# Where products and normalisation of an attention octet stand, in the first eight of 24 slots

## The chip, the core and the metric

The kernel runs on one core of a Trainium2 chip. The metric is the device time of one execution in microseconds (us). Of the engines, TensorE (PE in the profile; its weight loads are PEld) multiplies matrices, VectorE (DVE) and ScalarE (ACT) work on tiles, GpSimd (POOL) does small elementwise work, and SyncE (SP) issues most DMAs. Each engine runs its own instructions in the order in which they are written, and waits at semaphores for the others.

## The reference

Four sequences of 1024 rows and 256 features pass through two transformer layers. Layer norms are modulated by a conditioning vector; there are 16 heads of 16 features. Cut to what matters:

```
x = x + proj(softmax(q k^T / 4) v)            # 77 context keys, layer 0
h = ada_ln(x);  q, k, v = rope(h @ qkv_W)
x = x + g_msa * (softmax(mask(q k^T / 4)) v @ attn_out_W)   # self-attention
h = ada_ln(x)
x = x + g_x * (softmax(q kc^T / 4) vc @ co_W)               # 77 context keys, layer 1
h = ada_ln(x)
x = x + g_mlp * (gelu(h @ mlp_W1 + b1) @ mlp_W2 + b2)
```

The mask of the self-attention leaves, with the inputs of this case, one tile of 128 keys. The kernel finds that at run time and takes a branch for it; the change lies in this branch.

## The kernel before, in words

**Slots and octets.** The work is cut into half sequences of 512 rows. Each half passes through three attentions (layer 0, self-attention, layer 1), so there are 24 attentions, each a *slot*. The list `order` (L1816) says which half and which attention a slot is: slots 0 to 3, 6 and 7 have 77 context keys, slots 4 and 5 are self-attention with 128 keys; of the first eight only slot 7 belongs to layer 1. A slot has four *octets* o = 0 to 3, each for 256 rows and eight heads. Below, 5.1 is the second octet of slot 5.

**Steps of an octet.** `max_scores` (L1028, matmuls at L1055, and L1050 for the mask) computes scores with the rows on the partitions, into PSUM banks 0 to 3. `reduce` (L1067, VectorE, L1070) takes each row's maximum from them. `parts` (L1075, GpSimd) splits the maxima into three bfloat16 parts, `MaxTurn` (L1168, TensorE L1177, ScalarE L1183) turns these into a row. `scores` (L1089, matmuls at L1106, L1112, L1116) computes the scores again with the keys on the partitions, less the maximum, into the same banks 0 to 3. `exps` (L1121, ScalarE L1128) takes their exponentials, two instructions for an octet. `products` (L1134, matmuls at L1147) multiplies the exponentials by the values into bank 4. `normalise` (L1152, VectorE, L1157 to L1165) turns the outcome back and divides it: two transposes, a reciprocal and a product.

**Banks 0 to 3 are shared.** `scores` waits until the maximum step three octets ahead of it is reduced; a maximum step waits for the exponentials of the octet before whose scores stood in the banks. The maximum steps run three ahead: with the octet o of slot n goes the maximum step of octet o + 3 (`step_in`, L1832).

**Pieces.** All other work is cut into pieces: `Project` (L1187, TensorE L1203, VectorE L1215) multiplies a slot's heads by the output weights and adds to the residual, two for a slot, one for each 256 rows; `NormStats` (L1250 to L1257), `NormCenter` (L1277) and `NormTurn` (TensorE L1308, ScalarE L1319) make a norm; `Query` (L1339, L1345) and `RopeQuery` (also VectorE L1362 to L1366, GpSimd L1371) the queries; others the context's keys and values, the gates, and from slot 8 on the MLP (`Up`, `Down`). They use PSUM banks 5 to 7 in turn (`take`, L983). A written plan, `plan[n][at]` (L1820), has eight places for each slot, two for an octet: place 2o is the even one and 2o + 1 the odd one. `put` fills the plan; for slot 8 and later a loop (L1990 on) fills the places up with MLP pieces.

**Order before.** TensorE runs, for each octet, scores; products of the octet before; pieces of the even place; the maximum step; pieces of the odd place. VectorE runs normalisation of the octet before; pieces of the even place; the reduction; pieces of the odd place. ScalarE runs exponentials and then both places' pieces. The first Project of a slot stands at place 5 (odd, third octet), the second at place 2 of the next slot (even, second octet). A slot's first MaxTurn stands at place 6 of the slot before, its second at place 2.

Of the kernel before, what the change touches and what calls it, by code (L numbers as in the profile page):

```python
# [70 lines left out]
def build(nc, a, out):  # L71
    ctx = ExitStack()
    with ctx:
# [1748 lines left out]
        attends, slot_of, cross_count = [], {}, 0  # L1822
        for n, (b, u, layer) in enumerate(order):
# [5 lines left out]
            attends.append(Attend(n, b, u, layer, q))  # L1829
            slot_of[b, u, layer] = n  # L1830

        def step_in(octet):  # L1832

            n, k = (octet + 3) // 4, (octet + 3) % 4
            return (attends[n], k) if n < N else (None, k)

        def put(n, at, *pieces):
            plan[n][at].extend(pieces)
# [19 lines left out]
            return norm, to.q_pieces  # L1858

        for n in range(N):  # L1860
            put(n, 5, attends[n].outs[0])
            put(n + 1, 2 if n + 1 < N else 0, attends[n].outs[1])

        def project_out(b, u, layer):
            n = slot_of[b, u, layer]
            return n, attends[n].outs
# [72 lines left out]
        for b in range(B):  # L1939
            for u in range(2):  # L1940
                n = slot_of[b, u, 0]
                cross_norm(b, u)
            for u in range(2):
                n = slot_of[b, u, 0]
# [10 lines left out]
            n = slot_of[b, 0, None] - 1  # L1955
# [9 lines left out]
        for b in range(B):  # L1965
            for u in range(2):
                n, outs = project_out(b, u, 1)
# [191 lines left out]
        with nc.If(n_tiles < 2):  # L2159
            with nc.Block() as block:  # L2160
                @block.tensor
                def _(pe):
                    for piece in begin:
                        piece.pe(pe)
                    for k in range(3):
                        attends[0].max_scores(pe, k)
                        for piece in beside[k]:
                            piece.pe(pe)
                    for n, attend in enumerate(attends):
                        for o in range(4):  # L2170
                            attend.scores(pe, o)
                            if o:
                                attend.products(pe, o - 1)
                            elif n:
                                attends[n - 1].products(pe, 3)
                            for piece in plan[n][2 * o]:
                                piece.pe(pe)
                            of, k = step_in(4 * n + o)
                            if of is not None:
                                of.max_scores(pe, k)  # L2180
                            for piece in plan[n][2 * o + 1]:
                                piece.pe(pe)
                    attends[N - 1].products(pe, 3)
                    for at in range(8):
                        for piece in plan[N][at]:
                            piece.pe(pe)
# [19 lines left out]
                @block.vector  # L2206
                def _(dve):
                    for piece in begin:
                        piece.dve(dve)
                    for k in range(3):  # L2210
                        attends[0].reduce(dve, k)
                        for piece in beside[k]:
                            piece.dve(dve)
                    for n, attend in enumerate(attends):
                        for o in range(4):
                            if o:
                                attend.normalise(dve, o - 1)
                            elif n:
                                attends[n - 1].normalise(dve, 3)
                            for piece in plan[n][2 * o]:  # L2220
                                piece.dve(dve)
                            of, k = step_in(4 * n + o)
                            if of is not None:
                                of.reduce(dve, k)
                            for piece in plan[n][2 * o + 1]:
                                piece.dve(dve)
                    attends[N - 1].normalise(dve, 3)
                    for at in range(8):
                        for piece in plan[N][at]:
                            piece.dve(dve)  # L2230
# [639 lines left out]
```

How the kernel before makes its waits and increments, by code:

```python
                @block.vector  # L250
                def _(dve):
                    for t in range(n_tiles):
                        last = nc.vector.bn_stats(stats[:, t, :], x_tiles(t))
                    last.then_inc(stats_ready.sem, 1)
                    dve.wait_ge(stats_ready.sem, st0 + 1)
                    for t in range(n_tiles):
                        last = nc.vector.bn_aggr(mean_var[:, t, :], stats[:, t, :])
                    last.then_inc(stats_ready.sem, 1)
                    dve.wait_ge(stats_ready.sem, st0 + 2)
                    nc.vector.tensor_scalar(var_eps[:, 0:n_tiles], mean_var[:, 0:n_tiles, 1], EPS, None,
                                            ALU.add).then_inc(var_ready.sem, 1)
                    dve.wait_ge(rstd_ready.sem, rs0 + 1)
                    for t in range(n_tiles):
                        nc.vector.tensor_scalar(ctx_hat[:, t, :], x_tiles(t), mean_var[:, t, 0:1],
                                                rstd[:, t:t + 1], ALU.subtract, ALU.mult)\
                            .then_inc(xhat_ready.sem, 1)
                    for g in range(n_groups):
                        dve.wait_ge(xT_transposed.sem, xt0 + 2 * g + 2)
                        nc.vector.tensor_scalar(dst[:, 1, g * group_cols:(g + 1) * group_cols],
                                                ps[:, 2 * g + 1, 0:group_cols], norm_scale(1, g),
                                                norm_shift(1, g), ALU.mult, ALU.add)\
```

## Time and profile before

| | us |
|---|---|
| median of 3 runs | 1004.88 (1001.48 to 1006.93) |
| profiled execution | 1002.02 |
| its span | 999.8 |
| PE busy | 896.2 (90%), 7940 instructions |
| DVE busy | 585.9 (59%) |
| ACT busy | 420.1 (42%) |
| POOL busy | 143.0 (14%) |

The span is the time from the first to the last instruction that the profile shows. A busy share is an average over the whole span. The granted clock is given as a share of the full 2.4 GHz. In the waits, "A <- B" is the time in which A's engine stood idle before A until B let it go on. In the timeline a row is a run of like instructions with its start, its length, and in brackets the idle time before it.

### The profile page before, as it was taken

The numbers are of one execution on the slowest core, as the hardware profiler recorded it, in microseconds if no ns is written. First come the engines' busy times: TensorE is split into PE (matmuls) and PEld (weight loads), VectorE is DVE, ScalarE is ACT, GpSimd is POOL, SyncE is SP. The second block draws the span as 40 slices with busy tenths as digits, with TensorE's granted clock in tenths as the row PEclk, the third lists the DMA queues.
The fourth block names the chain that finished last, engine by engine and source line by source line (L and its number), as shares of the span: only waits on it lengthen the run. The fifth ranks groups of instructions, "written<-read, shape, count | busy, mean of one in ns | idle before, by whom it ended". The sixth has DMA issues, their size and how long they took to land.

```text
span 999.8 us, 18802 instructions
## 1 busy us (share of the span) xinstructions
PE 896.2 (90%) x7940; PEld 533.4 (53%) x7941; DVE 585.9 (59%) x1216; ACT 420.1 (42%) x523; POOL 143.0 (14%) x267
## 2 busy tenths in 40 slices
PE   5699898887788899999998999999998999998976
PEld 3456555443455445655665455655654456646545
DVE  3455887764777757457588666557656566651110
ACT  1223433222343266267332766267422775381220
POOL 3201220110111102011122112001210002010010
PEclk9777999998999999999998999999999999999989
DMA  8350000000000000010010000000000000000000
GB/s 281 106 168 2 2 2 2 1 1 1 2 1 2 2 1 1 1 43 1 2 44 1 1 1 2 1 22 1 2 22 1 1 2 2 22 1 16 6 21 25
DMA packets 15389, 20.35 MB, mean 20 GB/s; under 512 B 857, under 2 KB 13379, under 8 KB 15299
## 3 DMA queue, kind: packets, MB, share of 16 engines
q1 hardware_dynamic: 15055, 19.01, 5.7%
q8 instruction: 66, 1.08, 0.4%
q14 instruction: 25, 0.20, 0.1%
q10 hardware_dynamic: 243, 0.07, 0.0%
HBM read 14.88 MB, written 4.19 MB: 19 GB/s over the span
## 4 chain that ended last, share of the span: by engine, by line
PE 74%; DVE 14%; ACT 4%; issue 3%; POOL 0%; DVEq 0%; ACTq 0%
PE ps L1802 11%; PE ps L1781 10%; PE ps L1112 9%; PE ps L1147 8%; PE ps L1203 8%; PE ps L1055 7%; PE ps L1339 7%; DVE neg_max L1070 6%; PE ps L1050 3%; ACT arena L1128 2%; PE ps L1116 2%; PE ps L1308 2%; PE ps L1106 2%; DVE arena L1157 1%; DVE tile_max L1250 1%
## 5 line engine op out<-in xcount | busy, mean ns | idle before, releaser
L1128 ACT ACTIVATE arena<-ps 77x1024 f32<-77x1024 f32 (+1 forms) x128 | 123.9, 1018 | 200.1 <-PE ps L1116 199.9
L1070 DVE TENSOR_REDUCE neg_max<-ps 128x16 f32<-128x1232 f32 (+1 forms) x96 | 165.1, 1720 | 66.8 <-PE ps L1055 66.0
L1157 DVE STREAM_TRANSPOSE arena<-ps 128x512 f32<-128x512 f32 x96 | 68.7, 715 | 153.9 <-PE ps L1147 153.6
L1781 PE MATMUL ps<-arena,w 128*128 128x512 f32 x256 | 122.9, 613 | 7.8 <-ACT arena L1319 7.5
L1802 PE MATMUL ps<-w_gated,arena 128*128 128x256 f32 x512 | 115.7, 382 | 5.0 <-ACT arena L1787 5.0
L1802 PEld LDWEIGHTS ps<-w_gated,arena 128*128 128x128 f32 x512 | 95.7, 190 | 25.1 <-issue 11.1
L1128 ACT ACTIVATE arena<-ps,key_bias 77x1024 f32<-77x1024 f32 x64 | 67.6, 1105 | 83.2 <-PE ps L1116 83.1
L1112 PE MATMUL ps<-arena,k_ctx_all 32*77 32x256 f32 x1024 | 80.9, 402 | 20.3 <-DVE neg_max L1070 19.3
L1319 ACT ACTIVATE arena<-ps,affine 128x512 f32<-128x512 f32 x64 | 46.3, 774 | 99.1 <-PE ps L1308 90.1
L1781 PEld LDWEIGHTS ps<-arena,w 128*128 128x128 f32 x256 | 46.0, 193 | 56.2 <-issue 48.7
L1810 DVE TENSOR_TENSOR arena<-arena,ps 128x256 f32<-128x256 f32 x32 | 13.5, 422 | 103.6 <-PE ps L1802 100.8
L1787 ACT ACTIVATE arena<-ps,vec 128x512 f32<-128x512 f32 x64 | 44.0, 687 | 67.7 <-PE ps L1781 67.5
L1147 PE MATMUL ps<-arena,va_ctx 77*32 77x256 f32 x1024 | 72.3, 402 | 0.0
L1081 POOL CAST arena<-neg_max 128x32 bf16<-128x32 f32 x48 | 10.3, 214 | 427.5 <-DVE neg_max L1070 427.5
L1203 PE MATMUL ps<-w_gated,arena 128*128 128x256 f32 x256 | 63.5, 391 | 5.3 <-DVE arena L1165 4.1
L1263 POOL TENSOR_TENSOR max_rest<-max_rest 128x4 f32<-128x4 f32 x33 | 33.5, 1016 | 230.7 <-DVE max_rest L1257 230.3
L1112 PEld LDWEIGHTS ps<-arena,k_ctx_all 32*77 32x77 f32 x1024 | 33.8, 145 | 56.4 <-issue 34.6
L1055 PE MATMUL ps<-k_ctx_all,arena 32*128 32x154 f32 x1024 | 54.1, 327 | 10.4 <-ACT arena L1128 8.7
L1055 PEld LDWEIGHTS ps<-k_ctx_all,arena 32*128 32x128 f32 x1024 | 38.6, 192 | 41.2 <-ACT arena L1128 22.3
L1277 DVE TENSOR_SCALAR arena<-arena,tile_max,max_rest 128x256 f32<-128x256 f32 x132 | 58.6, 506 | 2.3 <-POOL max_rest L1263 2.3
L1116 PE MATMUL ps<-arena,pick_max 32*77 32x256 bf16 (+1 forms) x768 | 58.0, 276 | 0.0
L1203 PEld LDWEIGHTS ps<-w_gated,arena 128*128 128x128 f32 x256 | 46.4, 191 | 15.5 <-DVE arena L1165 6.4
(158 smaller groups left out, 1252.5 us busy)
## 6 DMA issues: line engine op xcount, KB each, us to landing
out<-arena SPq DMA_DIRECT2D x8, 512.0 KB, 2.9
arena<-in_x SPq DMA_DIRECT2D x4, 512.0 KB, 4.1
arena<-in_x SPq DMA_DIRECT2D x2, 1024.0 KB, 7.0
w<-in_mlp_W SPq DMA_DIRECT2D x2, 1024.0 KB, 10.8
w_gated<-in_adaLN_W SPq DMA_DIRECT2D x1, 1536.0 KB, 12.6
arena<-in_mask SPq DMA_DIRECT2D x1, 1024.0 KB, 12.0
arena<-in_adaLN_W SPq DMA_DIRECT2D x1, 768.0 KB, 12.6
w_qkv<-in_qkv_W SPq DMA_DIRECT2D x1, 768.0 KB, 8.0
```

Of the source, the lines that this page charges most:

```text
L1055: last = nc.tensor.matmul(ps[:, i, t * width:(t + 1) * width], self.q[rows, m, at:at + P], self.key_rows(rows, m).rearrange("p s k -> p (s ...
L1070: nc.vector.tensor_reduce(peaks[:, self.n % 2, h, :, :, 2 * m:2 * m + 2], ps[:, 0:GROUPS, 0:4 * self.keys].rearrange("p i (t s k) -> p i t ...
L1112: nc.tensor.matmul(ps[0:self.keys, i, s * Q:(s + 1) * Q], self.key_rows(rows, m)[:, s, :], self.q[rows, m, cols], start=not self.own, stop ...
L1116: last = nc.tensor.matmul(ps[0:self.keys, i, s * Q:(s + 1) * Q], pick_max[rows, 2 * m + s, 0:self.keys], rows_1[rows, self.n % 2, cols], s ...
L1128: nc.scalar.activation(weights_e[0:self.keys, o % 2, 2 * pair:2 * pair + 2] .rearrange("p i s q -> p (i s q)"), ps[0:self.keys, 2 * pair:2 ...
L1147: last = nc.tensor.matmul(ps[32 * j:32 * j + 32, 4, s * Q:(s + 1) * Q], self.value(8 * m + 2 * j + s), weights_e[0:self.keys, o % 2, j, s, :],
L1157: nc.vector.transpose(out_t[:, o % 2], ps[:, 4, :]).then_inc(out_read.sem, 1)
L1203: last = nc.tensor.matmul(bank_of(self.unit)[:, r * D:(r + 1) * D], heads_out[:, of.n % 2, c, at:at + P], weights[:, c, :], start=(c == 0) ...
L1277: nc.vector.tensor_scalar(of.hat(t), of.x(t), mean_4[:, of.k % 4, t, 0:1], rstd_4[:, of.k % 4, t:t + 1], ALU.subtract, ALU.mult)\
L1339: last = nc.tensor.matmul(bank_of(self.unit), self.w[:, c, self.m * P:(self.m + 1) * P], self.norm.dst[:, c, :], start=(c == 0), stop=(c = ...
L1781: last = nc.tensor.matmul(bank_of(self.unit), w_1[:, c, self.f * P:(self.f + 1) * P], xT_mlp[:, c, :], start=(c == 0), stop=(c == C - 1))
L1802: last = nc.tensor.matmul(bank_of(self.unit)[:, 0:D], hidden_1[:, f, self.t * P:(self.t + 1) * P], w_gated[:, 2 * C + f, :], start=(f == 0 ...
```

## The change

In slots 0 to 7 (`n < FIRST_MLP`, which is 8: the slot after the first attention of layer 1), products of the octet before no longer stand right behind an octet's scores on TensorE, but behind the maximum step, ahead of the odd place's pieces. On VectorE, normalisation of the octet before stands behind the reduction, no longer ahead of the even place's pieces. The first Project of each of these slots goes from place 5 to place 6, behind the MaxTurn that stands there and ahead of the other pieces of that place. Slots 8 to 23 keep their order. The diff:

```diff
--- before.py
+++ after.py
@@ -1829,6 +1829,20 @@
             attends.append(Attend(n, b, u, layer, q))
             slot_of[b, u, layer] = n
 
+        FIRST_MLP = slot_of[0, 0, 1] + 1
+
+        def products_before(pe, n, o):
+            if o:
+                attends[n].products(pe, o - 1)
+            elif n:
+                attends[n - 1].products(pe, 3)
+
+        def normalise_before(dve, n, o):
+            if o:
+                attends[n].normalise(dve, o - 1)
+            elif n:
+                attends[n - 1].normalise(dve, 3)
+
         def step_in(octet):
 
             n, k = (octet + 3) // 4, (octet + 3) % 4
@@ -1858,7 +1872,7 @@
             return norm, to.q_pieces
 
         for n in range(N):
-            put(n, 5, attends[n].outs[0])
+            put(n, 6 if n < FIRST_MLP else 5, attends[n].outs[0])
             put(n + 1, 2 if n + 1 < N else 0, attends[n].outs[1])
 
         def project_out(b, u, layer):
@@ -2169,15 +2183,15 @@
                     for n, attend in enumerate(attends):
                         for o in range(4):
                             attend.scores(pe, o)
-                            if o:
-                                attend.products(pe, o - 1)
-                            elif n:
-                                attends[n - 1].products(pe, 3)
+                            if n >= FIRST_MLP:
+                                products_before(pe, n, o)
                             for piece in plan[n][2 * o]:
                                 piece.pe(pe)
                             of, k = step_in(4 * n + o)
                             if of is not None:
                                 of.max_scores(pe, k)
+                            if n < FIRST_MLP:
+                                products_before(pe, n, o)
                             for piece in plan[n][2 * o + 1]:
                                 piece.pe(pe)
                     attends[N - 1].products(pe, 3)
@@ -2213,15 +2227,15 @@
                             piece.dve(dve)
                     for n, attend in enumerate(attends):
                         for o in range(4):
-                            if o:
-                                attend.normalise(dve, o - 1)
-                            elif n:
-                                attends[n - 1].normalise(dve, 3)
+                            if n >= FIRST_MLP:
+                                normalise_before(dve, n, o)
                             for piece in plan[n][2 * o]:
                                 piece.dve(dve)
                             of, k = step_in(4 * n + o)
                             if of is not None:
                                 of.reduce(dve, k)
+                            if n < FIRST_MLP:
+                                normalise_before(dve, n, o)
                             for piece in plan[n][2 * o + 1]:
                                 piece.dve(dve)
                     attends[N - 1].normalise(dve, 3)
```

## Rows read from the trace of the kernel before

**Rows 1.** The page's head and its clock line, 40 slices of the span.

```profile
span 999.8 us, 18802 instructions
...
PEclk9777999998999999999998999999999999999989
```

**Rows 2.** Busy time by stretch, slots 0 to 7: stretch, length, engines (instructions), clock, DMA.

```profile
57.05:92.10 35.05, 34.51 (x317) 23.07 (x317) 20.79 (x61) 10.52 (x13) 5.24 (x10) 0.81 0.27 93
92.10:121.62 29.52, 26.40 (x286) 15.87 (x285) 23.53 (x67) 11.72 (x15) 6.34 (x11) 0.94 0.01 1
121.62:151.91 30.29, 26.86 (x301) 15.72 (x301) 23.83 (x48) 12.17 (x17) 5.46 (x11) 1.00 0.00 1
151.91:187.23 35.32, 32.91 (x312) 19.45 (x313) 25.28 (x44) 9.04 (x13) 4.46 (x10) 1.00 0.01 2
187.23:226.64 39.41, 29.45 (x321) 16.06 (x322) 24.80 (x51) 10.44 (x13) 5.23 (x10) 0.96 0.00 1
226.64:259.68 33.04, 26.27 (x297) 14.51 (x297) 18.30 (x35) 9.75 (x12) 2.88 (x9) 0.90 0.01 1
259.68:287.27 27.59, 22.46 (x268) 13.38 (x269) 20.37 (x48) 12.33 (x17) 3.88 (x10) 1.00 0.01 1
287.27:317.02 29.75, 25.44 (x272) 14.55 (x272) 19.93 (x40) 12.71 (x18) 4.13 (x10) 1.00 0.01 1
```

**Rows 3.** Waits, 58.4 to 318.4 us: engine, line, releaser, total us, times, longest.

```profile
PE ps L1106 <- DVE neg_max L1070: 14.4, 7, 3.5
...
PE ps L1112 <- DVE neg_max L1070: 10.0, 11, 1.9
...
PE ps L1055 <- ACT arena L1128: 6.6, 8, 1.2
```

**Rows 4.** Timeline, third and fourth octets of slot 6: start, us, engine, instruction, idle before.

```profile
275.15 0.67 PE L1112 MATMUL ps<-arena,k_ctx_all 32*77 32x256 f32 x8 [0.86 <-DVE neg_max L1070]
...
276.40 1.07 PE L1147 MATMUL ps<-arena,va_ctx 77*32 77x256 f32 x16
...
276.51 1.93 ACT L1128 ACTIVATE arena<-ps 77x1024 f32<-77x1024 f32 x2 [1.59 <-PE ps L1116]
...
277.40 1.09 PE L1308 MATMUL ps<-const,arena 128*128 128x128 f32 x8
...
278.49 0.81 PE L1055 MATMUL ps<-k_ctx_all,arena 32*128 32x154 f32 x16
...
279.04 0.45 DVE L1165 STREAM_TRANSPOSE arena<-arena 128x256 f32<-128x256 f32 x1
...
279.41 1.40 DVE L1070 TENSOR_REDUCE neg_max<-ps 128x16 f32<-128x1232 f32 x1
...
279.54 1.99 PE L1203 MATMUL ps<-w_p,arena 128*128 128x256 f32 x8 [0.24 <-DVE arena L1165]
...
284.81 0.81 PE L1055 MATMUL ps<-k_ctx_all,arena 32*128 32x154 f32 x16 [0.81 <-ACT arena L1128]
```

**Rows 5.** Groups by shape, 58.4 to 318.4: instruction, count, busy us, mean ns, idle.

```profile
L1070 DVE TENSOR_REDUCE neg_max<-ps 128x16 f32<-128x2048 f32 x8 | 18.3, 2290 | 11.5 <-PE ps L1055 11.5
```

**Rows 6.** Timeline, first octet of slot 6.

```profile
263.76 1.98 PE L1339 MATMUL ps<-arena,w_cq 128*128 128x512 f32 x4
...
265.74 0.17 DVE L1257 TENSOR_SCALAR max_rest<-tile_max 128x4 f32<-128x4 f32 x1
...
267.31 0.67 PE L1112 MATMUL ps<-arena,k_ctx_all 32*77 32x256 f32 x8 [1.57 <-DVE neg_max L1070]
```

**Rows 7.** Busy time by stretch, second octet of slot 5.

```profile
235.50:242.40 6.90, 6.25 (x52) 3.04 (x53) 1.36 (x3) 2.32 (x3) 0.93 (x4) 0.51 0.01 2
```

**Rows 8.** Timeline of TensorE, first mask products of three octets in slots 4 and 5.

```profile
206.75 0.63 PE L1106 MATMUL ps<-arena,ident_bf 64*64 64x512 bf16 x8 [3.51 <-DVE neg_max L1070]
...
226.64 0.63 PE L1106 MATMUL ps<-arena,ident_bf 64*64 64x512 bf16 x8 [2.51 <-DVE neg_max L1070]
...
236.16 1.07 PE L1106 MATMUL ps<-arena,ident_bf 64*64 64x512 bf16 x8 [2.41 <-DVE neg_max L1070]
```

## Prediction

> **What bounds the kernel now.** I read the page first, then the busy time by stretch, the waits, and last the timeline, octet by octet. The page [rows 1] shows a span of 999.8 us and 1002.02 us for the profiled execution (2.2 us lie around the span); the median of the runs shown is 1004.88. TensorE is busy for most of it, and its granted clock is low at the start alone. The change touches slots 0 to 7, from 57.05 to 317.02 us, whose lengths are in [rows 2]: 260.0 us, with TensorE busy for 224.3, so some 36 us of idle time is all that better order can win there. Behind that stretch nothing changes, so what is won or lost by 317 us is taken to reach the end undiminished.
>
> The waits of the stretch [rows 3] name two kinds of idle time. TensorE waits 24.4 us in 18 waits for the maximum reduction on VectorE before an octet's scores (L1106 and L1112), and 6.6 us in 8 waits for ScalarE's exponentials before a maximum step (L1055). Both come from the same four PSUM banks: scores, exponentials, maximum step, reduction and the next scores use them one after the other. An octet is therefore a ring with two gaps for TensorE. Gap A is behind the scores, while ScalarE works; gap B is behind the maximum step, while VectorE reduces. Work in a gap is free until the gap is full.
>
> The sizes come from slot 6 [rows 4]. From one start to the next, scores cost TensorE 1.25 us (275.15 to 276.40), products 1.00 (to 277.40), and a norm's eight transposes 1.09 (to 278.49). The exponentials end 1.36 + 1.93 = 3.29 us after the scores begin, so the maximum step can start 3.35 us after them. A Project took 1.99 us, 1.88 in a row with other work, after it had waited 0.24 us for the normalisation. The reduction begins 0.88 us after the maximum step at the earliest and takes 1.43 (2.29 in the octets with self-attention keys, [rows 5]), so the next scores start 2.46 us after the maximum step, or later if gap B has more work. The maximum step itself holds TensorE 0.74 us in front of gap B; a query takes 1.91 [rows 6]. In self-attention I use 1.85 for scores, 2.37 for the maximum step, 3.95 in place of 3.35 and 4.85 in place of 2.46.
>
> **The change part by part.** It adds and removes no instruction and no transfer. No DMA, SyncE or GpSimd queue is reordered. (a) Products, 1.00 us, go from gap A to gap B. (b) Normalisation, 1.95 us (from just behind the products' end at 277.47 to 279.49, the end of L1165 in [rows 4]), goes from before the reduction to behind it. (c) Each slot's first Project goes from gap B of the third octet to gap A of the fourth.
>
> Where gap A was full, (a) shortens it by up to 1.00; where gap B is full, it lengthens that. The products wait for exponentials that are long done, and end 1.8 us after the maximum step's start, ahead of the reduction's end at 2.31, so normalisation follows the reduction at once. Queued behind it on VectorE are the odd places' evictions, statistics, rope steps and centres; they come up to 1.95 us later, but no longer hold back a reduction. Octet 6.0 (slot 6, first octet) shows what (b) takes away: statistics stood behind normalisation until 265.9 us, the reduction waited for them, and TensorE idled 1.57 us [rows 6]. Now the statistics run during the scores, and the octet is limited by TensorE: 3.35 + 0.74 + 1.00 + 1.91 = 7.0 instead of 7.63.
>
> (c) adds the wait. Normalisation ends 1.95 us behind the reduction. TensorE comes to the Project 0.15 + 1.25 + 0.12 (a maximum turn) behind it, and stands 0.4 us. Behind the Project stand a query or context piece and the maximum step, and on VectorE its eviction stands before the reduction.
>
> Slot 6 in full: 6.0 gives 7.0. In 6.1, turn and Project fill gap A to 3.35, so 7.0 again, where it was 7.84. In 6.2 the reduction is no longer late: 3.35 + 2.46 = 5.8, was 6.31 (275.15 until the Project ends, in [rows 4]). In 6.3 gap A is 1.25 + 0.12 + 0.43 + 1.88 = 3.68, and gap B has products and transposes: 3.68 + 0.74 + 1.00 + 1.06 = 6.5, was 5.81. Together 26.3 against 27.59 [rows 2], so -1.3.
>
> The same four sums, with each slot's own pieces read from the timeline, give (now, then):
> Slot 0: 35.05, 35.7; both gaps are full and a Project waits 0.7 for its normalisation.
> Slot 1: 29.52, 29.0. Octet 1.2 gains 1.2, as the Project leaves, but 1.3 loses 1.7: turn, Project and query now stand in its gap A, 3.9 us beside 2.0 of exponentials.
> Slot 2: 30.29, 28.2. 2.0 has queries in both gaps: 3.35 + 0.74 + 1.00 + 1.9 = 7.0. 2.1 has mask turns in gap B: 3.35 + 0.74 + 1.00 + 1.15 = 6.25. 2.2 is 7.0 too and loses most (8.79 now), a Project in front of a rope query. 2.3 has gap A of 1.25 + 0.12 + 1.88 + 1.91 = 5.16 and then 2.8, 7.97, as now, when VectorE held it.
> Slot 3: 35.32, 35.6; gains of 0.5 and 0.8, losses of 0.4 in 3.0 (keys and values fill gap B) and 1.2 in 3.3.
> Slot 4: 39.41, 39.2; 4.1 is bound by VectorE's context mean either way, 4.2 gains 1.2, 4.3 loses 1.0.
> Slot 5: 33.04, 30.2, at the same clock. 5.0: 3.95 + 4.85 = 8.8, was 9.52. 5.1 at half clock: scores 3.44, turn and Project 2.42, then 2.4, 8.25, was 10.19, with products in gap A and nothing in gap B. 5.2: 3.95 + 2.46 = 6.4, was 6.91. 5.3: 3.95 + 0.74 + 1.00 + 1.06 = 6.75, was 6.42.
> Slot 7: 29.75, 29.35; its octets follow slot 6, with more in gap B.
> By place in the slot: first octets -1.5, second -4.5, third -9.0, fourth +8.6. At the seam to slot 8 normalisation of the last octet stands behind a rope step and costs 0.15. The order alone gives -6.3 us.
>
> Four octets then have a norm's transposes right before their next scores, and ScalarE's two evictions (1.45 us) hold the exponentials back 0.1 each: +0.4.
>
> **The clock.** In [rows 7] the granted clock is 0.51, the lower level of 1.2 GHz, from 235.5 to 242.4 us. Before it TensorE had idled 2.41 us in gap B; the mask products of the scores then took 1.07 us [rows 8], against 0.63 for the same eight at 206.75, where a 3.51 us wait has just ended (slot 4's clock of 0.96, [rows 2], holds a fall that followed it). Price of a fall: TensorE was busy 6.25 of those 6.9 us, so it loses at most 3.1 us, and nothing where another engine sets the end; I take 1.3, a little under the middle, since most gaps have slack. The gap of 2.41 becomes 1.4, as products move into it: this fall goes, -1.9 (its scores and Project; its products are counted above). The wait of 3.51 hardly shrinks, and its fall now comes onto the scores of 4.2, +1.5. The gaps behind the exponentials in 4.0, 5.2, 6.0 and 7.0 grow from about 1.0 (0.81 before 6.3's maximum step, [rows 4]) to 2.1 us, as nothing stands in them any more. Waits of 1.57 [rows 6] and 2.51 [rows 8] went without a fall and 2.41 had one, so I count half of the four: +2.6 (bounds 0 and 12.4). The Trainium skill, in "TensorE: Matmul & The Clock Gate", section "A second HAM failure mode: psum-queue depth-cycling", says that TensorE's short idle moments between groups of matmuls that pass through PSUM banks can make the clock fall again and again. By that rule all four gaps bring a fall; of its mechanism the trace shows the one above, and slots 6 and 7, at 1.00 with such gaps of 1 us, speak against the rule at that size.
>
> **Sum.** -6.3 + 0.4 - 1.9 + 1.5 + 2.6 = -3.7 us: 998.3 against the profiled 1002.02, and 1001.2 against the median of 1004.88.
>
> **The rivals.** Faster, at 997.5: the gaps of 2.1 us bring no fall, and the early fall on slot 1's first scores (its clock is 0.94 in [rows 2]) misses them as the work shifts, some 1.1. That is -6.3 + 0.4 - 1.9 + 1.5 - 1.1 = -7.4. For it: the clock of 1.00 in slots 6 and 7. Against it: their gaps double.
> No change, at 1005.6: the third octets keep only the Project's wait (8 times 0.24, about 2) of their 9.0, because statistics and centres, now behind normalisation, make the reduction late again, while the fourth octets lose their 8.6 in full: -1.5 - 4.5 - 2 + 8.6 + 0.15 = +0.7. For it: VectorE is busy 23.8 of 30.3 us in slot 2 and 23.5 of 29.5 in slot 1. Against it: in slots 5 to 7 it is idle for a quarter of the time or more.
> Slower, at 1012.9: all four longer gaps bring a fall at its full 3.1, and the one at 235.5 stays: -6.3 + 0.4 + 1.5 + 12.4 = +8.0. It is slower than before from the second full-price fall. For it: 2.41 us sufficed. Against it: it wants the worst phase each time.
> That the order does not change can be left out: it is written out for each engine.
>
> **How the numbers follow.** Forecast 0.40, faster rival 0.33, no change 0.17, slower rival 0.10. About 0.5% (5.0 us) is what a measurement of this kernel can tell from no change. Beyond it lie 0.85 of the faster rival and 0.3 of the forecast (it may be off by 2 us, and three runs spread over 5): 0.40. Slower by as much: 0.8 of the slow rival and a tenth of no change, 0.10. The rest, 0.50, is no change. The range goes from 994, the faster rival with a spread of 3 us, to 1007, which takes in no change and leaves out the slow rival.
>
> **What would show it.** In the profile after: TensorE's waits for the reduction (24.4 us) fall to under 15, while those for the exponentials (6.6) grow to over 10; VectorE's reduction starts 0.88 us behind the maximum step in 6.0 and 6.2; the first Project waits about 0.4 us for its normalisation in slots 0, 1 and 6; 1.3 is longer than now by 1 to 2 us; slots 2 and 5 lose most. It is wrong if slots 2, 5 and 6 don't shorten, if the clock over slots 4 to 7 falls below that of now, or if the time beyond 317 us changes by more than 2 us.

## The result and the profile after

The changed kernel takes 993.21 us (median of four runs, 992.0 to 994.8), beside 1003.18 us for the kernel before in the runs next to it (four runs, 1001.38 to 1006.93). The ratio is 0.9895, 95% interval 0.9868 to 0.9922. So it is 10.0 us faster where 3.7 were forecast, and it lies below the range. The profiled execution took 994.8 us. Head and clock line of its page:

```profile
span 992.6 us, 18802 instructions
...
PEclk7699999999999799999998999999999999999989
```

The busy time by stretch answers to [rows 2]; columns: stretch, length, then busy time and instructions of TensorE, weight loads, VectorE, ScalarE and GpSimd, granted clock, DMA share, GB/s.

```profile
55.99:88.04 32.05, 29.86 (x316) 21.20 (x317) 20.26 (x61) 10.40 (x13) 5.52 (x10) 0.95 0.35 117
88.04:117.51 29.47, 26.61 (x285) 16.01 (x285) 22.00 (x64) 11.09 (x14) 6.79 (x11) 0.94 0.01 1
117.51:145.47 27.96, 27.01 (x302) 15.47 (x301) 23.44 (x49) 11.21 (x15) 5.98 (x11) 1.00 0.01 1
145.47:180.58 35.11, 33.12 (x314) 19.28 (x313) 24.80 (x44) 10.37 (x15) 4.92 (x10) 1.00 0.01 2
180.58:220.22 39.64, 29.65 (x321) 16.55 (x322) 24.71 (x52) 10.33 (x13) 5.76 (x10) 0.96 0.00 1
220.22:248.49 28.27, 23.42 (x297) 13.22 (x297) 18.38 (x36) 8.96 (x11) 3.40 (x9) 1.00 0.00 1
248.49:276.34 27.85, 23.97 (x269) 13.76 (x268) 20.35 (x49) 12.12 (x16) 4.14 (x10) 0.94 0.01 1
276.34:305.54 29.20, 25.36 (x274) 14.22 (x273) 20.39 (x43) 13.24 (x18) 4.65 (x10) 1.00 0.01 1
```

The eight slots take 249.55 us in place of 259.97, and slot 0 begins 1.06 us earlier. Slot 8, whose own order is as before, gives 4.4 us back (42.83 us, 38.43 before; falls of the clock on 8.0 and 8.2). So the two profiled spans are 7.2 us apart, and the medians 10.0. Slot 5, at a clock of 0.90 before, now runs at 1.00, and slot 0 at 0.95, not 0.81; slot 6 is at 0.94, not 1.00.

TensorE's waits from 57.3 to 306.9 us, the same stretch as in [rows 3]; columns: engine, line, releaser, total us, times, longest.

```profile
PE ps L1106 <- DVE neg_max L1070: 10.7, 8, 3.3
PE ps L1055 <- ACT arena L1128: 10.7, 10, 2.2
...
PE ps L1112 <- DVE neg_max L1070: 2.8, 3, 1.6
```

For the reduction TensorE waits 13.5 us now (24.4 before), for the exponentials 10.7 (6.6): both as predicted (under 15, over 10). The timeline of slot 6 shows how; columns: start, us, engine, instruction, idle before.

```profile
251.86 1.17 PE L1055 MATMUL ps<-k_ctx_all,arena 32*128 32x154 f32 x16 [2.05 <-ACT arena L1128]
252.96 1.94 PE L1147 MATMUL ps<-arena 128*32 128x256 f32 x16
253.08 1.44 DVE L1070 TENSOR_REDUCE neg_max<-ps 128x16 f32<-128x1232 f32 x1 [1.28 <-PE ps L1055]
...
257.10 0.67 PE L1112 MATMUL ps<-arena,k_ctx_all 32*77 32x256 f32 x8
...
267.44 0.81 PE L1055 MATMUL ps<-k_ctx_all,arena 32*128 32x154 f32 x16 [1.00 <-ACT arena L1128]
268.18 1.07 PE L1147 MATMUL ps<-arena,va_ctx 77*32 77x256 f32 x16
268.31 1.44 DVE L1070 TENSOR_REDUCE neg_max<-ps 128x16 f32<-128x1232 f32 x1 [0.78 <-PE ps L1055]
269.67 0.70 DVE L1157 STREAM_TRANSPOSE arena<-ps 128x512 f32<-128x512 f32 x1
269.81 0.67 PE L1112 MATMUL ps<-arena,k_ctx_all 32*77 32x256 f32 x8 [0.56 <-DVE neg_max L1070]
...
271.29 0.29 PE L1177 MATMUL ps<-ident_bf,arena 128*128 128x128 bf16 x2 [0.16 <-POOL arena L1087]
271.66 1.59 PEld L1203 LDWEIGHTS ps<-w_p,arena 128*128 128x128 f32 x8 [0.25 <-DVE arena L1165]
271.66 1.99 PE L1203 MATMUL ps<-w_p,arena 128*128 128x256 f32 x8
```

In 6.2 (from 264.09) the reduction begins 0.87 us behind the maximum step and normalisation follows it directly, as predicted. An octet's scores wait for the reduction of the maximum step that stands just ahead of them, which is that of two octets further on, not three. In 6.0 (from 248.49) the gap behind the scores has grown to 2.05 us. After it the clock falls: the maximum step takes 1.17 us there and 0.81 in 6.2, the products 1.94 and 1.07, and the reduction begins 1.22 us behind the maximum step. Below, a *fall* is such a stretch at the lower level of 1.2 GHz. The waits that [rows 8] shows in slots 4 and 5 have become, in the profile after (4.2, 5.0 and 5.1):

```profile
200.10 0.63 PE L1106 MATMUL ps<-arena,ident_bf 64*64 64x512 bf16 x8 [3.30 <-DVE neg_max L1070]
...
220.22 0.63 PE L1106 MATMUL ps<-arena,ident_bf 64*64 64x512 bf16 x8 [1.50 <-DVE neg_max L1070]
229.03 0.63 PE L1106 MATMUL ps<-arena,ident_bf 64*64 64x512 bf16 x8 [1.41 <-DVE neg_max L1070]
```

2.51 has become 1.50, and 2.41 has become 1.41. No fall follows either of them.

### The profile page after: what moved, and what is told of

It reads as the page before. It is cut to its first block, busy times and chain, and to the rows that moved or that the text cites. A ratio compares the mean times of both kernels' runs of the same rounds, so it can differ in the third digit from the quotient of the medians.

```text
span 992.6 us, 18802 instructions
## 1 busy us (share of the span) xinstructions
PE 893.8 (90%) x7940; PEld 532.4 (54%) x7941; DVE 584.1 (59%) x1216; ACT 419.2 (42%) x523; POOL 146.5 (15%) x267
## 4 chain that ended last, share of the span: by engine, by line
PE 73%; DVE 13%; ACT 7%; issue 2%; POOL 0%; DVEq 0%; ACTq 0%
PE ps L1802 11%; PE ps L1781 10%; PE ps L1112 8%; PE ps L1055 8%; PE ps L1203 8%; PE ps L1339 8%; PE ps L1147 7%; DVE neg_max L1070 5%; ACT arena L1128 4%; PE ps L1050 3%; PE ps L1308 2%; PE ps L1116 2%; PE ps L1106 2%; DVE tile_max L1250 1%; DVE arena L1277 1%
## 5 line engine op out<-in xcount | busy, mean ns | idle before, releaser
L1810 DVE TENSOR_TENSOR arena<-arena,ps 128x256 f32<-128x256 f32 x32 | 13.5, 422 | 103.6 <-PE ps L1802 100.7
L1147 PE MATMUL ps<-arena,va_ctx 77*32 77x256 f32 x1024 | 70.2, 393 | 0.0
L1277 DVE TENSOR_SCALAR arena<-arena,tile_max,max_rest 128x256 f32<-128x256 f32 x132 | 58.4, 505 | 2.3 <-POOL max_rest L1263 2.3
L1116 PE MATMUL ps<-arena,pick_max 32*77 32x256 bf16 (+1 forms) x768 | 57.3, 275 | 0.0
## 6 DMA issues: line engine op xcount, KB each, us to landing
w<-in_mlp_W SPq DMA_DIRECT2D x2, 1024.0 KB, 10.7
```

Of the source, the lines that this page charges most:

```text
L1116: last = nc.tensor.matmul(ps[0:self.keys, i, s * Q:(s + 1) * Q], pick_max[rows, 2 * m + s, 0:self.keys], rows_1[rows, self.n % 2, cols], s ...
L1147: last = nc.tensor.matmul(ps[32 * j:32 * j + 32, 4, s * Q:(s + 1) * Q], self.value(8 * m + 2 * j + s), weights_e[0:self.keys, o % 2, j, s, :],
L1277: nc.vector.tensor_scalar(of.hat(t), of.x(t), mean_4[:, of.k % 4, t, 0:1], rstd_4[:, of.k % 4, t:t + 1], ALU.subtract, ALU.mult)\
```

## The experiments

Two theories stood against each other. One says that order alone brings the gain, so that octets get shorter and the clock takes little or gives little. The other says that a good part is the clock, because gaps that brought falls are gone. Unless said otherwise, each diff is against the changed kernel, and "the stretch" is from 1.1's start to 8.3's start, the part that the change reaches and where falls can be told from order.

**The three moves one by one.** e1 leaves products behind the scores, so (b) and (c) alone are done:

```diff
-                            if n >= FIRST_MLP:
-                                products_before(pe, n, o)
+                            products_before(pe, n, o)
...
-                            if n < FIRST_MLP:
-                                products_before(pe, n, o)
```

> Half of the change: VectorE normalises behind the reduction in slots 0 to 7 and the first Project stands at place 6, but TensorE keeps products right behind the scores (gap A). Theory 1 (each octet is a ring of two gaps, its length the larger of the waits and of TensorE's work in each gap; what the order gained is 6 us and the rest of the 10 us is TensorE's granted clock): slots 6 and 7, whose gap A behind the exponentials is empty in the first octets, get shorter than in the changed kernel, 25.4 and 26.8 us at full clock; slots 3 and 4, where products, turn, Project and another piece now stand together in gap A of the fourth octet, get longer, 36.0 and 40.5. In sum some 4.5 us faster than before, 998, 3 us either way for the clock. Rival (the gain is the normalisation that no longer stands ahead of the reduction, all 10 us of it): as fast as the changed kernel, 993.

Measured: 1015.83 us, ratio 1.0117 [1.0062, 1.0171]. A miss, and on the other side. The octets are shorter where that was expected (6.0 6.00 us, 7.0 6.18, 7.2 6.18), but 4.3 takes 13.04 and 1.3 9.99, and falls stand in slots 1, 4, 5 and 8. Octet 6.1 also stays at 7.84: an eviction and a centre stand ahead of its reduction, which the expectation overlooked. The stretch in one row, with the columns of the busy time above:

```profile
103.00:352.79 249.79, 210.87 (x2208) 121.65 (x2207) 173.10 (x362) 82.95 (x109) 41.46 (x82) 0.95 0.01 1
```

e2 does (a) alone, with normalisation ahead of the reduction on VectorE and the Project at place 5:

```diff
-            put(n, 6 if n < FIRST_MLP else 5, attends[n].outs[0])
+            put(n, 5, attends[n].outs[0])
...
-                            if n >= FIRST_MLP:
-                                normalise_before(dve, n, o)
+                            normalise_before(dve, n, o)
...
-                            if n < FIRST_MLP:
-                                normalise_before(dve, n, o)
```

> The other half alone: TensorE issues products behind the maximum step in slots 0 to 7, VectorE still normalises ahead of the reduction, and the first Project stays at place 5. Theory 1: the reduction now waits for products (1.07 us) and normalisation (1.95) behind the maximum step, so it starts 3.75 us after the maximum step's start and not 0.88; an octet with the 77 keys takes 3.35 + 5.33 = 8.7 us and more, one of self-attention 11.8. Some 6 us for each of the eight slots, 1050 us. Rival (products in gap B are the whole gain, as gap A gets shorter): faster than before, under 1000.

Measured: 1117.66 us, ratio 1.1115 [1.1048, 1.1182], far more than expected. Its waits (whole execution) and its stretch:

```profile
PE ps L1112 <- DVE neg_max L1070: 47.0, 22, 3.5
...
PE ps L1106 <- DVE neg_max L1070: 28.0, 11, 4.9
```

```profile
107.48:460.80 353.32, 256.57 (x2207) 145.00 (x2207) 170.93 (x358) 82.30 (x109) 37.74 (x82) 0.80 0.00 1
```

Products behind the maximum step hold normalisation, this holds the reduction, and the next scores wait for it. The clock of 0.80 adds to the damage: TensorE is busy for 256.57 us of the stretch with work that takes 205.55 in the kernel before (its row stands further down). The loss is 112 us where some 44 were expected.

e3 does (a) and (b) and leaves the Project at place 5:

```diff
-            put(n, 6 if n < FIRST_MLP else 5, attends[n].outs[0])
+            put(n, 5, attends[n].outs[0])
```

> The change without its third part: products and normalisation move, but each slot's first Project stays at place 5, behind the products that its normalisation waits for. Theory 1: it waits for the reduction (1.43) and normalisation (1.95) behind the maximum step, so the third octet gets 3.7 us longer (slot 6: 9.5 instead of 5.8), the fourth 0.3 to 2 shorter; in sum 18 us more than the changed kernel, 1011, slower than before. Rival (Project's place is a detail, since TensorE has other work there): within 3 us of the changed kernel, 993 to 996.

Measured: 1040.23 us, ratio 1.0351 [1.0293, 1.0409]. The place is as expected (third octets: 6.2 11.27 us, 7.2 13.84), the size is not. In 6.2:

```profile
303.21 0.45 DVE L1165 STREAM_TRANSPOSE arena<-arena 128x256 f32<-128x256 f32 x1
303.71 3.78 PE L1203 MATMUL ps<-w_p,arena 128*128 128x256 f32 x8 [2.41 <-DVE arena L1165]
307.42 1.15 PE L1112 MATMUL ps<-arena,k_ctx_all 32*77 32x256 f32 x8
```

The Project waits 2.41 us for normalisation, which is the wait expected, and then runs at half clock: 3.78 us, where it took 1.99 in [rows 4]. By the sums that the three expectations hold, the clock took as much as the order in each of these kernels, or more. None of the three was run with its gaps filled, so this split is argued and not shown.

**The same two kernels once more.** e4 is the kernel before, e8 the kernel after, without an edit, to see what repeats.

> The kernel before, unchanged, profiled once more. Theory 1: every octet that runs at full clock in both profiles has the same length within 0.1 us; the falls of the clock come at other places, above all before 100 us, and they make up all the difference of the two spans, some 2 to 4 us. Rival (the clock's falls follow from the order of the work alone): the falls come at the same octets, and the lengths of slots 0 and 5 repeat (35.05 and 33.04 us) within 0.3.

> The changed kernel, unchanged, once more, as the yardstick for the three others. Theory 1: octets at full clock repeat within 0.1 us; the falls come at partly other octets (in slot 0 above all, where the order is the same up to the third octet); median within 3 us of 993.2. Rival (falls belong to the order): the falls come at 71, 88, 201, 252, 310 and 324 us as in the first profile.

Measured: e4 1006.91 us (one run), e8 992.99 us, ratio 0.9881 [0.9843, 0.9919]. Octets that hold no fall repeat to 0.02 us. In slot 0 of the kernel before even the falls repeat (35.05 and 35.04 us), though e4's expectation had them move there above all. Elsewhere they don't: 4.2 of the kernel before took 10.20 us in the first profile and 10.96 in e4, 5.0 9.52 and 11.10, 5.1 10.19 and 8.91; 8.2 of the kernel after 13.16 and 10.46. The same octets as in [rows 8], in e4:

```profile
208.07 1.07 PE L1106 MATMUL ps<-arena,ident_bf 64*64 64x512 bf16 x8 [3.51 <-DVE neg_max L1070]
...
228.71 0.63 PE L1106 MATMUL ps<-arena,ident_bf 64*64 64x512 bf16 x8 [2.51 <-DVE neg_max L1070]
...
229.91 0.88 PE L1112 MATMUL ps<-arena 32*128 32x256 f32 x8
...
239.81 0.63 PE L1106 MATMUL ps<-arena,ident_bf 64*64 64x512 bf16 x8 [2.41 <-DVE neg_max L1070]
240.37 1.24 PE L1112 MATMUL ps<-arena 32*128 32x256 f32 x8
```

The waits are the same to 0.01 us, and the falls are not. Behind the wait of 2.51 us, 5.0 holds a fall in e4, which sets in 1.2 us after the wait, and none in the first profile. In 4.2 and 5.1 both profiles hold one, at different moments: in 5.1 on the mask products in [rows 8] and 0.56 us later in e4, in 4.2 the other way round (10.20 and 10.96 us, where e6, below, has 8.82 without). A gap makes a fall possible; whether it comes, and how long after the gap, differs by execution.

**Gaps filled.** e5 is the kernel after, e6 the kernel before, both with throw-away matmuls into the bank of products wherever TensorE stood long in slots 4 to 8 (extra work, nothing left out). The core of e5, without the two calls of `fill`, ahead of the even place's pieces and behind the maximum step; e6 has the same with its own places, and behind the maximum step alone:

```diff
+        FILL_A = {(4, 0): 3, (5, 2): 3, (6, 0): 3, (7, 0): 3}
+        FILL_B = {(4, 0): 2, (4, 1): 3, (4, 2): 2, (4, 3): 2, (5, 0): 2, (8, 1): 3}
+
+        def fill(pe, where, n, o, read):
+            halves = where.get((n, o), 0)
+            if halves:
+                pe.wait_ge(out_read.sem, 4 * n + o + read)
+            for _ in range(halves):
+                nc.tensor.matmul(ps[:, 4, 0:D], w_qkv[:, 0, 0:P], w_qkv[:, 0, 0:D], start=True, stop=True,
+                                 skip_group_check=True)
```

> The changed kernel with throw-away matmuls (128x256, some 0.49 us each, into the bank of products) in TensorE's longest idle gaps: three in gap A of octets 4.0, 5.2, 6.0 and 7.0, two or three in gap B of 4.0 to 4.3, 5.0 and 8.1. They add work and nothing to the output. Theory 1 (the order gains 6 us, as its octets say, and the rest is falls of the clock behind idle gaps): no fall between 180 and 335 us, every other octet as long as before the filling; 4.2 at 9.0, 6.0 at 7.0, 8.0 at 8.4, 8.2 at 10.5 us; 1 to 6 us faster than the changed kernel without them on the same chip, depending on the falls that one has; some 990. Rival (falls come of something else than idle gaps, and the filling is work like any other): as many falls, and 0 to 2 us slower than the changed kernel.

> The kernel before with the same kind of throw-away matmuls in its longest gaps: two to four in gap B of octets 4.0, 4.1, 4.3, 5.0, 5.1 and 8.1. Theory 1: no fall between 185 and 340 us, 5.1 at about 7.3 us in place of 10.2 or 8.9, slot 4 0.9 to 1.6 shorter; 3 to 5 us faster than before, 1001. The difference to the filled changed kernel is then the order's 6 us and what slot 0 does, 6 to 9. Rival (all 10 us come from the order): the difference between the two filled kernels stays 10 or more.

Measured: e5 990.98 us, ratio 0.9851 [0.9813, 0.9889]; e6 999.95 us, ratio 0.9947 [0.992, 0.9974]. Both times are as expected, and so are the falls but for one in e6. In the gap of 6.0 in e5:

```profile
252.91 1.56 PE L1854 MATMUL ps<-w_qkv 128*128 128x256 f32 x6
255.03 0.81 PE L1055 MATMUL ps<-k_ctx_all,arena 32*128 32x154 f32 x16 [0.56 <-ACT arena L1128]
```

The throw-away matmuls do not move the maximum step (3.37 us behind the scores' start at 251.66, as in the profile after), and it runs in 0.81 us; 6.0 takes 7.02 us in place of 8.61. So the gap brought the fall, and not the work behind it. The stretch in the kernel before, in e6, in the kernel after and in e5:

```profile
100.26:344.88 244.62, 205.55 (x2209) 119.21 (x2208) 172.72 (x358) 82.93 (x109) 37.84 (x82) 0.97 0.01 1
```

```profile
101.31:342.34 241.03, 210.35 (x2245) 124.52 (x2244) 172.70 (x358) 82.75 (x109) 37.66 (x82) 0.99 0.01 1
```

```profile
96.09:337.80 241.71, 209.24 (x2211) 120.74 (x2210) 172.38 (x360) 82.10 (x109) 40.38 (x79) 0.96 0.01 1
```

```profile
99.07:334.15 235.08, 215.14 (x2262) 125.76 (x2262) 172.18 (x360) 82.04 (x109) 40.64 (x79) 0.99 0.01 2
```

In e6 the one fall left in the stretch stands on 8.0 (9.90 us, 8.23 without), in e5 on 1.3 (9.36, 8.27 without). With the shortest length of each octet over the profiles of a kernel and its filled twin, the stretch is 239.33 us before and 233.96 after: **the order is worth 5.4 us there**. Filling wins 5.1 us for the kernel before (1005.08, the median of the runs beside it, to 999.95). For the kernel after it wins 2.0 by the medians (992.99 in e8 to 990.98) and 3.0 by the ratios (0.9881 and 0.9851). So the gaps of the new order cost some 2 to 3 us less than those of the old. All these ran side by side, but the intervals of the ratios reach 2.7 to 3.8 us to either side, so this difference is not clear of noise. Between the two filled kernels 9.0 us are left, of 12.1 between the unfilled ones beside them.

**Slot 0 apart.** e10 changes slot 0 alone, e11 slots 1 to 7 alone:

```diff
-        FIRST_MLP = slot_of[0, 0, 1] + 1
+        FIRST_MLP = 1
```

```diff
-            put(n, 6 if n < FIRST_MLP else 5, attends[n].outs[0])
+            put(n, 6 if 1 <= n < FIRST_MLP else 5, attends[n].outs[0])
...
-                            if n >= FIRST_MLP:
+                            if not 1 <= n < FIRST_MLP:
...
-                            if n < FIRST_MLP:
+                            if 1 <= n < FIRST_MLP:
```

> The change in slot 0 alone; slots 1 to 23 as before. Theory 1 (in slot 0 TensorE is busy all the time and it is the falls of the clock that the new order shifts): slot 0 and octet 1.0 together take 40 to 42.6 us instead of the 43.2 that all three profiles of the order before have; 1 to 3 us faster than before. Rival (the prediction's own sum: order only, a Project's wait for its normalisation): 0.7 us slower than before in these octets at the same falls, no change in the total.

> The change in slots 1 to 7 alone; slot 0 and slots 8 to 23 as before. Theory 1: slot 0 takes 35.05 us as before, with the same two falls of 6.8 us, and octets 1.1 to 7.3 take the lengths of the changed kernel at full clock, 5.6 us less than the order before: 995 to 997, 2 to 3 us slower than the changed kernel. Rival (slot 0 matters for nothing but its phase): as fast as the changed kernel, 993.

Measured: e10 1006.45 us, ratio 1.0004 [0.9971, 1.0036]; e11 995.0 us, ratio 0.9893 [0.9845, 0.9942]. Slot 0 with octet 1.0 behind it, in the kernel before, in e10, in the kernel after and in e11:

```profile
57.05:100.26 43.21, 42.67 (x388) 27.43 (x388) 25.41 (x79) 13.13 (x16) 5.24 (x10) 0.80 0.22 75
```

```profile
58.64:103.06 44.42, 42.90 (x388) 27.69 (x388) 24.98 (x79) 12.90 (x16) 5.49 (x10) 0.81 0.22 74
```

```profile
55.99:96.09 40.10, 37.91 (x388) 25.50 (x388) 23.87 (x76) 13.02 (x16) 6.20 (x13) 0.91 0.28 93
```

```profile
55.55:95.77 40.22, 37.87 (x388) 25.05 (x388) 23.96 (x76) 13.02 (x16) 5.93 (x13) 0.92 0.28 94
```

The length goes with the clock and not with the order. At about 0.80 the old order takes 43.2 us and the new one 44.4; at about 0.91 they take 40.2 and 40.1. The profile after is short in slot 0 by its clock, and e11 has that clock with the old order there. The theory that slot 0's gain belongs to the change there fell: e10 is as slow as the kernel before, and e11 by its ratio as fast as the whole change (0.9881 in e8, 0.9895 above), as its rival had it.

**A tighter order.** e7 puts products early or late by octet, whichever gave the shorter octet so far:

```diff
+        EARLY = {(2, 0), (2, 2), (3, 0), (3, 2), (6, 0), (7, 0), (7, 2), (7, 3)}
...
-                put(at, 6, to.q_pieces[0])
+                put(at, 7 if at == 4 else 6, to.q_pieces[0])
...
-                            if n >= FIRST_MLP:
+                            if n >= FIRST_MLP or (n, o) in EARLY:
...
-                            if n < FIRST_MLP:
+                            if n < FIRST_MLP and (n, o) not in EARLY:
```

> The changed kernel with products back behind the scores (gap A) in octets 2.0, 2.2, 3.0, 3.2, 6.0, 7.0, 7.2 and 7.3 alone, where gap A is empty enough and gap B full, and with slot 4's query moved from place 6 to place 7, out of the gap that it shared with a Project. Theory 1: these octets take the lengths that the two kernels with either order showed at full clock: 6.8, 6.5, 8.6, 8.2, 6.0, 6.2, 6.2 and 6.9, together 4.7 us less, and 4.3 takes 9.2 instead of 10.4; 987.5 in all, the clock's falls aside (2 to 4 us either way). Rival (an octet's length depends on its neighbours' order, since VectorE's queue carries delays over): half of that or less, 990 to 993.

Measured: 995.53 us, ratio 0.9886 [0.9843, 0.993]. The octets came out as summed (2.2 6.08 us, 6.0 6.02, 7.2 6.18), though 2.3 (8.34 for 7.73) and 3.3 (9.48 for 9.05) grew beside them. In the profile, falls on 4.0 (10.21, 8.81 without), 5.2 (7.05, 6.32 without), 8.0 (11.09) and 8.2 (13.29) took it back: the stretch takes 237.91 us, in e8 237.59. One of the six runs took 987.40 us, the theory's time; it has no profile. e9 is a like order with gaps filled, e12 has more of them filled:

```diff
+        EARLY = {(2, 2), (3, 0), (6, 0), (7, 0), (7, 2), (7, 3)}
-        FILL_A = {(3, 2): 2, (4, 0): 3, (5, 2): 3, (6, 0): 2, (7, 0): 2}
-        FILL_B = {(1, 2): 2, (4, 0): 2, (4, 1): 3, (4, 2): 2, (5, 0): 2, (8, 1): 4}
+        FILL_A = {(3, 2): 2, (4, 0): 3, (5, 2): 3, (6, 0): 2, (6, 2): 2, (7, 0): 2, (7, 2): 2, (7, 3): 2}
+        FILL_B = {(1, 2): 2, (4, 0): 2, (4, 1): 5, (4, 2): 2, (5, 0): 2, (8, 1): 4}
```

(The lines with a minus are those of e9, with a plus those of e12; `EARLY` is in both.)

> The order chosen octet by octet (products behind the scores in 2.2, 3.0, 6.0, 7.0, 7.2 and 7.3, behind the maximum step elsewhere in slots 0 to 7, slot 4's query at place 7) and throw-away matmuls in the idle gaps that are left, from 1.2 to 8.1. Theory 1 (octet lengths add up; what the order by octet lost in its own run was the clock, behind gaps in slots 3, 5, 7 and 8): octets as in the run by octet, 6.0 at 6.0, 7.0 at 6.2, 7.2 at 6.2, 4.3 at 9.2, and no fall from 110 to 330 us: 4 to 5 us less than the filled changed kernel, 986 to 987, the fastest of all. Rival (a tighter order loses what it gains by falls that filling does not stop): 990 to 993.

> As e9 (every octet in the order that was shorter at full clock, gaps filled with throw-away matmuls into banks of products), with fillers added in 6.2, 7.2, 7.3 and one more in 4.1, where e9's falls of the clock stood or may stand. Theory (falls follow the gaps just before them, and each filled gap takes its own fall away): octets at full clock as in e9, the falls at 4.2 (9.56 us in e9) and 6.3 (7.57) go to 8.8 and 6.5, the octets 1.1 to 8.3 take 241 to 242.5 us against 244.2, and the time is 986 to 988 us, ratio about 0.982. Rival (the falls move to the next gap that is left open, as in e7, so that filling a few more gaps only shifts them): 3 or more falls of 3.4 us remain in octets 1.1 to 8.3, at other places, these take 244 to 246 us, and the time is 990 to 991 us, ratio about 0.985.

Measured: e9 990.52 us, ratio 0.9838 [0.9792, 0.9885], a miss, with falls on 4.2 (9.56 us), 6.3 (7.57) and 8.0 (11.10). e12 987.46 us, ratio 0.9831 [0.9798, 0.9865]: the falls on 4.2 (now 8.81) and 6.3 (6.53) are gone and none comes elsewhere in the stretch, which runs at full clock:

```profile
100.34:332.38 232.04, 218.66 (x2280) 128.16 (x2280) 172.07 (x360) 82.39 (x109) 40.66 (x79) 1.00 0.01 2
```

So the falls are as the theory has them: a filled gap takes its own fall away and does not hand it on. The octets 1.1 to 8.3 take 242.6 us, 1.6 less than in e9. The time says less: e9 and e12 ran beside different runs of the kernel before, by the ratios they are 0.7 us apart, and 3.9 us of the difference of their profiles lie behind 8.3's start (655.36 and 651.44 us), where nothing was changed. The fillers are not free here: 7.2 takes 6.99 us and 7.3 7.96, where e9 has 6.18 and 6.90. By its median, e12 is the fastest of all that ran, though its interval overlaps those of e5 and e9.

## Why the prediction was wrong

**The failing step is the clock's.** The prediction set it at -1.9 + 1.5 + 2.6 = +2.2 us, a loss, and took the falls of one profile for those of the kernel. With an order worth -5.4 us, the measured -10.0 leaves -4.6 for the clock and for what lies ahead of 1.1, a gain. The falls in the stretch, as its length above the 239.3 or 234.0 us without falls, cost 5.3, 9.0 and 10.9 us in three profiles with the old order there (before, e4, e10) and 7.7, 3.6 and 7.8 in three with the new one (after, e8, e11). That is 8.4 and 6.4 in the mean, so -2, as by filling; the prediction read the lowest of the first three. The pieces:

- The fall at 235.5 goes: right. In the four profiles with the new order from 1.1 on (after, e5, e8, e11) 5.1 takes 6.41 to 6.42 us, where 10.19 - 1.9 - 1.9 = 6.4 was summed, the order and the fall at 1.9 each. Against the 7.32 us of e6 the order gave 0.9 and the fall 2.9.
- The fall behind the 3.5 us wait lands on 4.2's scores, +1.5: right in its place and wrong in its size. In the profile after and in e11 the wait is 3.30 and 4.2 holds a fall (9.71 and 10.37 us); in e8 an earlier fall in 4.1, which costs nothing there, shortens the wait to 1.88, and 4.2 takes 8.81. But the 10.20 us that the prediction took for 4.2 before held a fall already, as e6 (8.82) shows. So 4.2 changes by -1.4 to +0.2 us in all, where -1.2 + 1.5 was summed.
- Half of the four longer gaps bring a fall, +2.6: one of four in the profile after and in e8, two in e11. 6.0 fell in all three (8.61 to 8.67 us against 7.02), 5.2 in e11 alone (5.3 behind it takes 7.70, 6.72 without), 4.0 and 7.0 in none; in e7, behind the same gaps, 4.0 and 5.2 fell. In the changed kernel that is 1.6 to 2.6 us.
- Missed: 5.0, full in the profile that was read (9.52 us), fell in e4 and e10 (11.10, 11.09). The wait of 2.51 us in front of it is 1.50 now, and no profile of the new order has a fall there. Missed on the other side: 6.3 falls in e8 and e11 (7.56 and 7.64 us, 6.53 without), behind waits of 1.00 and 0.56 us, a size at which the prediction expected none. In e8:

```profile
270.23 0.81 PE L1055 MATMUL ps<-k_ctx_all,arena 32*128 32x154 f32 x16 [1.00 <-ACT arena L1128]
...
272.60 1.15 PE L1112 MATMUL ps<-arena,k_ctx_all 32*77 32x256 f32 x8 [0.56 <-DVE neg_max L1070]
```

The Trainium skill says in "TensorE: Matmul & The Clock Gate", section "A second HAM failure mode: psum-queue depth-cycling", that short idle moments between groups of matmuls that pass through PSUM banks can bring the clock down again and again. The falls of 6.3 agree, and so do e5 and e6, where filling took falls away; a fall at all four gaps, as the prediction read the rule, came in no profile of the changed kernel.

**The order was nearly right.** By slot, forecast and as measured on octets free of falls (us, shortest length before and after):

| slot | forecast | measured | |
|---|---|---|---|
| 0 | +0.65 | -0.1 to +1.2 | with octet 1.0, at like clock |
| 1 | -0.5 | +0.1 | 1.1 to 1.3; 1.3 +1.6 (forecast +1.7) |
| 2 | -2.1 | -2.3 | 2.2 -1.8 |
| 3 | +0.3 | -0.2 | 3.0 +0.2, forecast +0.4 |
| 4 | -0.2 | +0.7 | 4.2 0.0, forecast -1.2 |
| 5 | -2.8 | -1.9 | 5.1 -0.9, forecast -1.9 at half clock |
| 6 | -1.3 | -1.3 | 7.0, 7.0, 5.7, 6.5 as summed |
| 7 | -0.4 | -0.6 | |
| 8.0 | +0.15 | +0.2 | |

Without slot 0 that is -5.4 where about -6.9 was summed. The two larger misses have one source: lengths of 4.2 and 5.1 that held a fall were taken as lengths of the order. The rival of no change, by which the third octets keep about 2 us of their gain and the fourth lose 8.6, fell: in slots 1 to 7 the third octets gain 5.5 us and the fourth lose 4.8. The +0.4 for ScalarE's evictions is inside the measured octets.

**The signs.** Waits for the reduction and for the exponentials, the reduction's start in 6.2, the longer 1.3 and the clock over slots 4 to 7 (0.96 before, 0.97 after) came as written; slots 2 and 5 lose most where falls are left out. In 6.0 the reduction starts 1.22 us behind the maximum step in the profile after, at half clock, and 0.87 in e8. The Project's wait is smaller than the 0.4 us written: in slot 6 its weight load waits 0.25 us for normalisation. Two signs of being wrong came true in the profile after, the first in part: slot 6 does not shorten (27.59 to 27.85 us, with 6.0's fall; 26.27 in e5), and the time beyond slot 8's start changes from 682.8 to 687.1 us, with falls on 8.0 and 8.2 (683.2 in e8). So what is won by 317 us does not always reach the end undiminished. Behind 8.3's start it does (654.95 us before, 654.81 after). The faster rival, at 997.5, came nearer in time but not by its mechanism: it has no fall at the four longer gaps, and 6.0 fell in all three profiles of the changed kernel. The slower rival's falls at all four longer gaps came in no profile of the changed kernel.

**The sum as shown.** Order in the stretch -5.4; gaps there -2 to -3, by filling them in both kernels, not clear of noise; together -7.4 to -8.4, of the -10.0 above or of the -12.1 beside e5 and e6. The rest, 1.6 to 4.7 us, lies ahead of 1.1, which starts at 100.26, 101.59 (e4) and 101.31 us (e6) in the old order and at 96.09, 99.73 (e8) and 99.07 (e5) in the new one, 2.8 earlier in the mean. It is made of the start of slot 0 (57.05 us before, 55.99 after; 58.10 in e6, 56.44 in e5) and of the clock in it (43.21 and 40.10 us; 43.21 and 42.63). e10 and e11 show that the order in slot 0 does not make it; what does stays open. The mean granted clock of all runs agrees with a gain of this size: 0.9565 before (52 runs) and 0.9644 after (10 runs). Among the 52 runs of the kernel before 0.001 of clock goes with 0.69 us (correlation -0.88), so 0.0079 would be 5.5 us, beside the 4.6 above. This is a correlation and not an experiment.

## What to carry to other kernels

Before an octet's length enters a sum, look at the granted clock inside it: without a fall, the lengths of one kernel repeat to 0.02 us, while one profile's falls are a draw that a second profile changes. When an order is changed, list the gaps of the engine whose clock can fall as a term of its own; to learn what they cost, fill them with throw-away work, in both kernels. Moves that shift one ring among several engines belong together: here the three parts that were run made the kernel 12 to 112 us slower (ratios 1.0117 to 1.1115), and the whole made it 10 us faster.

## What the runs showed of the hardware that was not expected

Gaps of 2.0 to 2.5 us before TensorE's next work brought the lower clock in some executions and not in others, with the same wait to 0.01 us (2.51 us in front of 5.0: no fall in the first profile, a fall in e4). It set in at once (5.1 in [rows 8]) or 1.2 us after the gap (5.0 in e4). Behind waits of no more than 1.00 us it came too (6.3 in e8 and e11). In the stretch a kernel's falls cost from 3.6 to 10.9 us by profile, beside the 5.4 that the whole order is worth. Throw-away matmuls of 1.56 us held the clock up in 6.0 and did not delay the work behind them.
